# Zeros for TensorE at the start of a transformer kernel: one fp32 matmul on 128 rows becomes four float32r matmuls on 32 rows each

**Trace summary.** One profiled execution on the slowest core, in us unless ns is written; L12 is line 12 of the kernel. 1 busy time (PEld: TensorE's weight loads), 2 busy tenths in 40 slices (PEclk: granted clock), 3 DMA queues, 4 the chain that ended last, 5 costly groups with the idle time before them and its releaser, 6 DMA issues.

```text
span 809.7 us, 22490 instructions; the slowest of 8 cores (804.7 to 809.7 us)
## 1 busy us (share of the span) xinstructions
PE 749.6 (93%) x7868; PEld 426.5 (53%) x7868; DVE 599.8 (74%) x1491; ACT 551.9 (68%) x1070; POOL 187.0 (23%) x309
## 2 busy tenths in 40 slices
PE   6799999999999999999999999988989988898996
PEld 5454544555554655535565555543553443344995
DVE  4898888998888889868989898832162599991433
ACT  3266976878877888777887978892341386578542
POOL 2222222314414131521341512230010011410000
PEclk9599999999999999999999999999999999999999
DMA  8364302010102010100210010020112120000000
GB/s 179 98 164 132 84 21 67 22 26 6 41 2 69 23 42 3 32 15 9 81 26 23 25 48 2 9 80 7 50 41 72 53 61 2 2 3 1 2 7 7
DMA packets 38568, 33.18 MB, mean 41 GB/s; under 512 B 6976, under 2 KB 33600, under 8 KB 38208
## 3 DMA queue, kind: packets, MB, share of 16 engines
q1 hardware_dynamic: 37600, 30.97, 14.6%
q10 hardware_dynamic: 864, 0.79, 0.4%
HBM read 16.23 MB, written 0.26 MB: 20 GB/s over the span
## 4 chain that ended last, share of the span: by engine, by line
PE 73%; ACT 9%; issue 8%; DVE 8%; DMA 1%; SPq 0%; POOL 0%; ACTq 0%; POOLq 0%; DVEq 0%
PE psum L1330 19%; PE psum L1272 12%; PE psum L1285 9%; PE psum L1453 7%; ACT probs L1615 6%; DVE parts L1730 5%; PE psum L1392 4%; PE psum L1384 4%; PE psum L1301 4%; PE psum L1355 2%; PE psum L1416 2%; PE psum L1522 2%; PE psum L1531 2%; PE psum L1443 2%; PE psum L1350 1%
## 5 line engine op out<-in xcount | busy, mean ns | idle before, releaser
L1730 DVE TENSOR_REDUCE parts<-psum 128x4 f32<-128x512 f32 (+1 forms) x704 | 402.7, 618 | 68.3 <-PE psum L1272 45.2
L1615 ACT ACTIVATE probs<-psum 128x512 f32<-128x512 f32 (+1 forms) x736 | 377.3, 588 | 107.8 <-PE psum L1301 52.0
L1272 PE MATMUL psum<-k_buf,q_buf 64*128 64x512 bf16 (+3 forms) x896 | 192.8, 342 | 14.9 <-ACT probs L1615 5.1
L1330 PE MATMUL psum<-probs,v_aug 128*18 128x256 f32 (+3 forms) x2816 | 192.7, 387 | 10.4 <-ACT probs L1615 8.9
L1285 PE MATMUL psum<-q_buf,k_buf 64*128 64x256 bf16 (+3 forms) x1408 | 187.1, 274 | 4.8 <-ACT probs L1615 1.6
L1272 PEld LDWEIGHTS psum<-k_buf,q_buf 64*128 64x128 bf16 x896 | 62.1, 95 | 108.8 <-issue 34.5
L1301 PE MATMUL psum<-eye,later 64*128 64x64 bf16 (+1 forms) x1280 | 114.5, 208 | 0.0
L1330 PEld LDWEIGHTS psum<-probs,v_aug 128*18 128x18 f32 x2816 | 64.8, 97 | 78.1 <-ACT probs L1615 26.6
L1285 PEld LDWEIGHTS psum<-q_buf,k_buf 64*128 64x128 bf16 x1408 | 72.0, 94 | 58.0 <-ACT probs L1615 26.1
L1301 PEld LDWEIGHTS psum<-eye,later 64*128 64x128 bf16 x1280 | 84.0, 96 | 21.9 <-issue 3.3
L1116 POOL CAST max_bf<-neg_max 128x8 bf16<-128x8 f32 (+1 forms) x60 | 11.7, 195 | 300.0 <-DVE neg_max L1740 278.9
(11 more groups left out here) (171 smaller groups left out, 806.7 us busy)
## 6 DMA issues: line engine op xcount, KB each, us to landing
q_buf<-q_part SPq DMA_DIRECT2D x60, 64.0 KB, 2.1
k_buf<-k_part SPq DMA_DIRECT2D x30, 128.0 KB, 2.4
q_buf<-q_part SPq DMA_DIRECT2D x24, 128.0 KB, 2.4
k_buf<-k_part SPq DMA_DIRECT2D x48, 64.0 KB, 2.1
f<-in_layer_f SPq DMA_DIRECT2D x8, 256.0 KB, 4.3
th<-in_tern_h SPq DMA_DIRECT2D x2, 1024.0 KB, 7.4
f<-in_moe_w SPq DMA_DIRECT2D x8, 256.0 KB, 4.5
th<-in_moe_w SPq DMA_DIRECT2D x8, 256.0 KB, 3.4
```

Of the source, the lines that this page charges most:

```text
L1272: mm = nc.tensor.matmul(b[:, col:col + m], queries_of(u)[rows, pair, r * P:(r + 1) * P], k_buf[rows, u.layer % 2, pair, kb * HALF:kb * HAL ...
L1330: mm = nc.tensor.matmul(bank(PV_BANK)[32 * h:32 * h + SUMS, c0:u.W], v_augs[u.layer % 2][:, j, u.team // 2 * TEAM + h, (HD + 1) * u.part:( ...
L1615: nc.scalar.activation(probs[:, at % PROBS, 0:u.seen(i)], b, ACT.Exp).then_inc(A["exp_done"], 1)
L1730: taken = nc.vector.tensor_reduce(parts[:, r, h, c:c + m // P], b[:, col:col + m].rearrange("p (c k) -> p c k", k=P), op=ALU.max, axis=AX.X)
```

**Timings so far.**

| | before |
|---|---|
| median of 3 executions | 811.73 us (809.03 to 851.58) |
| the profiled execution, slowest core (2) | 809.7 us |
| the other cores in it | 804.7 to 808.9 us |
| PE busy, share of the span | 749.6 us, 93% |
| DVE busy | 599.8 us, 74% |
| ACT busy | 551.9 us, 68% |
| mean granted TensorE clock, core 2 | 0.974 |
| PE in the chain that ended last | 73% |
| memset of the 128x128 zeros on POOL, from 0.90 us | 0.20 us |

**Reference program.**

```python
def reference(...):
    # x: (4, 1024, 128), float32
    x = _layernorm(x + _L0_attn_ref(x, ...))   # 4 pre-norm layers: causal attention with ALiBi
                                               # (16 heads of 8), GELU feed-forward 128-512-128
...
    # then a ternary gated feed-forward (128-512-512-512-128), differential attention
    # (16 heads) and 8 experts with top-1 routing, each with a residual and a layer norm
```

**Patch.** The tile of zeros grows from 128 to 512 columns and becomes float32r. Each round of zeros is four matmuls, one for each group of 32 rows, each into its own PSUM bank (4 to 7), with 128 to 512 columns by a table. At the start there are 16 rounds and not 13; behind the first transposes there are still three. Over 16 rounds the table gives 5,120 columns per group, over the three rounds 1,280. The memory set aside for descriptors of dynamic DMA is set to 1,024.

```diff
-        zeros = sb("zeros", [P, P])
+        zeros = sb("zeros", [P, HALF], F32R)
...
-            nc.gpsimd.memset(zeros[:], 0.0).then_inc(S0["memset"], 1)
+            nc.gpsimd.memset(zeros[:].bitcast(F32), 0.0).then_inc(S0["memset"], 1)
...
+                WARM_COLS = (512, 512, 256, 256, 128, 128, 384, 384)
+
                 def keep_busy(n):
 
                     for t in range(n):
-                        nc.tensor.matmul(bank(PV_BANK)[:, token_cols(t)], zeros[:, :], zeros[:, :], start=True, stop=True)
+                        for group in range(4):
+                            rows, cols = slice(32 * group, 32 * (group + 1)), WARM_COLS[t % len(WARM_COLS)]
+                            nc.tensor.matmul(bank(4 + group)[:, 0:cols], zeros[rows, 0:P], zeros[rows, 0:cols], start=True, stop=True)
...
                 pe.wait_ge(S0["memset"], 2)
-                keep_busy(13)
+                keep_busy(16)
...
-    nc = bacc.Bacc("TRN2", target_bir_lowering=False)
+    nc = bacc.Bacc("TRN2", target_bir_lowering=False, dynamic_dma_scratch_size=1024)
```

More of the change, by code:

```diff
@@ L7 @@
 BF16 = mybir.dt.bfloat16
+F32R = mybir.dt.float32r
 ALU = mybir.AluOpType
```

**Effect.** New time over old: 1.0043, so close to no change.

The changed kernel takes 813.97 us (median of 8 runs, 813.39 to 815.78) beside 810.61 us for the kernel before in the same series: 3.4 us more. The ratio is 1.0043, with a 95% interval of 1.0029 to 1.0056.

The account below looks back on a forecast made before the run. The start was taken as bound by the load of x, its statistics and the normalised tile, with zeros only filling a wait. 811.7 + 0.3, less perhaps 1 us by chance of the clock, gave 811 us, range 805 to 819.

Parts of the forecast that it names:

- The step that failed: the clock: Start of kernel: granted clock already 1.00 up to 12 us; its later fall stays, shifting by a microsecond or two either way.
- The streaming of the zeros: Before the first transposes: 5,120 columns per group take 3.9 to 6.2 us, ending between 5.6 and 7.9 us.
- The way to 821 us: Zeros at the start: groups run one after another, or float32r in several passes; 15.6 us of streaming, transposes about 9 us late.
- The three rounds behind the transposes: Before the first projection: 1,280 columns take about 1.0 to 1.5 us for 0.83, losing 0 to 0.4 us.
- The later start: Start of the zeros: memset of a tile four times as wide delays them from 1.16 to about 1.7 us.
- the sum: Whole kernel: 811.7 + 0.3, less perhaps 1 us by chance of the clock, gives 811 us.

**Why the prediction was wrong.**

The prediction was 811 us, within 2%, with no clear change; the kernel became 0.43% slower, 3.4 us (813.97 against 810.61 us).

**The main cause.** The zeros of the changed kernel, above all those at the start, no longer bring TensorE's clock up and hold it up until the first projections are done. In the profiled execution of the changed kernel the clock rose too late on two cores (after 14 us) and fell again by 10.2 us on the other six, and the first projections took 3.05 to 3.78 us on all eight; before, seven cores kept the clock and took 1.95 or 1.96 us. On the slowest core of each the second set of transposes began at 18.72 us and not at 16.11 us, and the first scores at 27.67 us and not at 24.84 us. Two remedies, each by itself, take most of it back while the rest of the change stays. With the same number of columns on all 128 rows, a stretch of the same 5.07 us, the ratio to before is 1.0009 (0.9999 to 1.0020), though only three of eight cores then had first projections of 1.95 or 1.96 us. With four more rounds in the groups of 32 rows, a stretch of up to 6.30 us that ends as late as 7.77 us, it is 1.0010 (0.9998 to 1.0022), and all eight cores had them. So it takes both, zeros in groups of 32 rows and a stretch no longer than this one: changing either takes most of the loss back. Why the groups count for less stays open.

**The step that failed: the clock.** The prediction said that the clock "is already 1.00 up to 12 us" and that only its fall after the idle stretch from 12 to 16 us was at stake, worth a microsecond or two either way. It took the upper level as given, and so put the loss of it at nothing; the runs showed it to be worth most of the 3.4 us. The trace of before pointed to it: 26 records of zeros took 5.52 us, 0.212 us each, and six more of the same shape behind the transposes 0.83 us, 0.138 us each. Most of the early ones ran at the lower level while the clock column read 1.00, since that column counts only what is on record, and the record begins with the first rise (6.12 us on that core). And one core of before (core 3, transposes in 1.08 us) had already lost the upper level at 8.0 us; its six records behind the transposes took 1.49 us, 0.248 us each. The Trainium skill (TensorE: Matmul & The Clock Gate, "What's actually happening") says that the throttled state is the default and that activity releases it; by that rule the traces agree, with 0.212 us against 0.138 us.

**The size of the missed term.** On the slowest core of each profiled execution, after against before: transposes end at 9.23 us and not 8.61, the first projection starts at 10.53 us and not 9.63, the four records of projections take 3.78 us and not 1.95. These are 0.9 + 1.83 = 2.7 us, and 2.6 us is how much later the second transposes begin. By the end of the profiled execution 2.0 us of it is left, and the medians differ by 3.4 us. A core takes 808.6 us after and 806.7 us before (means over the executions that the ratios use; those of before are of the later series), 1.9 us more, as much as the first scores begin later on the mean of eight cores (26.38 us for 24.47). The slowest core takes 811.7 us for 808.8, 2.9 us more. The last 0.6 us lies outside the cores' spans: the time exceeds the longest of them by 1.6 or 1.7 us in all executions before, and by 2.3 to 2.8 us in seven of eight after. Of the other kernels only the one with the new zeros at the start and the old ones behind the transposes has such a surplus, of 2.2 to 2.5 us in seven of ten. What it is, the runs do not show. Nor does every microsecond lost at the start arrive at the end: with fp32 zeros in the groups of 32 rows the first scores began at 27.29 us on the mean, later than in the changed kernel, and the ratio was only 1.0016 (1.0003 to 1.0030). There seven of eight cores took less than 781 us from the first scores to the end, and in the changed kernel one of eight, for no reason that was found.

**What held.** The streaming of the zeros was sized rightly: 3.9 to 6.2 us were expected and 5.07 us measured, from 1.48 us (about 1.7 was expected) to 6.55 us, so they delay nothing by themselves. The four groups do overlap: 64 matmuls on 32 rows took 5.07 us and 16 on 128 rows 5.06 us. The way to 821 us with the groups one after another did not happen. The three rounds behind the transposes were expected to take 1.0 to 1.5 us and took 0.85 us at the upper level and 1.44 us at the lower. Behind the old zeros at the start they are innocent: with these and the new ones behind the transposes the ratio was 1.0000 (0.9989 to 1.0012). Behind the new start they may have a part: with the old zeros put back behind the transposes four of eight cores had first projections of 1.95 or 1.96 us, and in the changed kernel none. The later start is innocent too: with the old zeros started 0.32 us late it was 1.0003 (0.9993 to 1.0013). With the new zeros at the start alone it was 1.0031 (1.0018 to 1.0045), most of the loss. The measured 813.97 us lies within the stated range of 805 to 819 us, but only because the missing term is small beside that range: the sum gave 0.7 us less than before, and the kernel became 3.4 us slower.

**What to carry to other kernels.**

When a change touches work that has no output, ask what that work keeps alive, and price the loss of it: here half the speed of the first projections. Read the clock at the start of a trace from the same shape at two places, not from the clock column, and read it on every core, because one core that already loses it shows how thin the margin is. Do not judge filler by how long it keeps TensorE busy or by the idle time behind it alone: the old zeros kept the clock over 1.11 to 2.45 us of idle time on seven cores, the new ones lost it over 1.41 to 1.92 us, and four more rounds of the new ones, with 0.26 to 1.23 us behind them, kept it on all eight.

**What the runs showed of the hardware.**

- Busy is not enough to bring the clock up. 128 records of fp32 zeros on 32 rows kept PE busy for 7.16 us without a gap that the profile shows, and on none of eight cores was the clock up at the transposes (1.11 us for four); 26 records of fp32 zeros on 128 rows in at most 5.92 us, started at the same 1.48 us, had it up on all eight.
- At equal start, length, type and columns, zeros on 128 rows and on four groups of 32 rows differ: ratio 1.0009 against 1.0043. Why the groups count for less, by the rows or by what lies between their many small matmuls, was not separated.
- The clock differs from core to core in one execution of one program: in the changed kernel it first rose at 4.83 us on one core and at 14.73 us on another, and with the new zeros at the start and the old ones behind, first scores began between 22.74 and 27.47 us.
